# Label sums by matmul, gates in token order and outputs accumulated in PSUM, in a four-layer sequence kernel

### What is the reference?

```
L0: keep the 64 largest keys r**(1/mean(x)) of each sequence; x = x * mask
L1: x = x + g_msa * (attention(ln(x)) @ Wo + bo)         # 16 heads of 8, gates g from silu(c) @ Wc + bc
    x = x + g_mlp * (gelu(ln(x) @ W1 + b1) @ W2 + b2)
L2: self = [x, cond] @ W_self.T + b_self
    for d in 0, 1:                                       # d = 1: adjacency transposed
        A    = adj (first 20 keys);  edge = A.sum(-1) > 0;  bias = A @ w_bias + b_bias
        out += gat(self, where(edge, q.k, -9e15) + bias)  # 16 heads
    x = x + relu(self + out)
L3: x = x + attention(film(rms(x))) ; x = x + gelu(film(rms(x)) @ w1 + b1) @ w2 + b2
```

### What was edited?

The adjacency is loaded transposed (key and label on partitions, 352 rows in three groups), converted to float on ScalarE, and summed on TensorE by a block matrix of `w_bias` and of ones; VectorE then has two operations for each pair of chunks and one transpose, and ScalarE copies the result to the places of the scores. Gates are computed with sequences on partitions, spread over the tokens by 32 small transfers, and the layer-1 outputs are accumulated in token order on top of their bias (a bf16 matmul with the bias split in three parts). The relation's sums are accumulated in PSUM. The dummies in two places become fewer, the order of the loads changes, and all `TURNS` are new.

```diff
-        adjs = sb("adjs", [P, NT, S * NL], I32)
+        adjs = [pr2[g][:, :, :, :, :].bitcast(I32).rearrange("p i g r k -> p (i g r k)") for g in range(len(GROUPS))]
...
+            for g, n in enumerate(GROUPS):
+                sp.dma_start(adjs[g][0:n, :], adjT[P * g:P * g + n, :]).then_inc(ld_adj[g], 16)
...
+            sp.wait_ge(gates_done, 1)
+            for b in range(B):
+                sp.dma_start(gates[S * (b % BT):S * (b % BT) + S, b // BT, :],
+                             gaten[b:b + 1, :].unsqueeze(1).to_broadcast([1, S, 2 * D])).then_inc(ld_own[b // CB], 16)
...
+            for g, n in enumerate(GROUPS):
+                act.wait_ge(ld_adj[g], 16)
+                act.activation(adjf[g][0:n, :], adjs[g][0:n, :], ACT.Copy).then_inc(adj_float, 1)
...
                 elif name == "zero":
                     act.memzero(vb[1][i][:, :, :, :, 0:R * DH])
+                    act.wait_ge(edge_mm, 1)
+                    act.wait_ge(biasb_done, 1)
                     act.memzero(pr2[i][:, :, :, :, NONGT:])
...
+                elif name == "edge":
+                    act.wait_ge(edge_in, 3)
+                    src = edges[S * i:S * i + S, :, :, :].rearrange("p a (g b2) s -> p a g b2 s", b2=2)
+                    for b2 in range(2):
+                        for j2 in range(2):
+                            at = S * (2 * j2 + b2)
+                            last = act.activation(edgeb[i][at:at + S, :, :, :], src[:, :, :, b2, :], ACT.Copy)
+                    last.then_inc(edge_done, 1)
...
-            def edge_bias(part, c):
+            def edge_bias(part):
+                half, r = part // 2, 2 * S * (part // 2)
+                if part in (0, 2):
+                    dve.wait_ge(edge_mm, 1)
+                    at[half]["noedge"] = step(
+                        dve.tensor_scalar(noedge[:, half, :], edge_sum[half][2 * S:P, :], 0.0, NEG,
+                                          ALU.is_le, ALU.mult))
+                elif part in (1, 3):
...
+                    dve.scalar_tensor_tensor(
+                        out=edges[r:r + 2 * S, 1, :, :].rearrange("p b s -> p (b s)"),
+                        in0=edge_sum[half][0:2 * S, :], scalar=colof("bedge")[0:2 * S, :], in1=noedge[:, half, :],
+                        op0=ALU.add, op1=ALU.add).then_inc(edge_in, 1)
                 else:
+                    dve.wait_ge(edge_in, 2)
+                    dve.transpose(edges[:, 0, :, :].rearrange("p b s -> p (b s)"),
+                                  edges[:, 1, :, :].rearrange("p b s -> p (b s)")).then_inc(edge_in, 1)
...
             def gate(m, c):
+                at[c]["gated"] = step(
+                    dve.tensor_tensor(xm[c][:, :].rearrange("p (t d) -> p t d", d=D),
+                                      b_lo[c].rearrange("p (t d) -> p t d", d=D),
+                                      gates[:, T * c:T * c + T, D * m:D * m + D], ALU.mult))
+            def add_gated(c):
+                dve.wait_ge(dve_step, at[c]["gated"])
+                dve.tensor_tensor(xres[c][:, :, :], xm[c][:, :].rearrange("p (t d) -> p t d", d=D),
+                                  xres[c][:, :, :], ALU.add).then_inc(x_ready[c], 1)
...
-                elif (name, i) == ("rel", 0):
+                elif name == "rel":
                     dve.wait_ge(turned[c], turned_at["self"])
-                    dve.wait_ge(pool_did[c], pool_at["both"])
...
+                    dve.scalar_tensor_tensor(out=xres[c][:, :, :], in0=a_lo[c].rearrange("p (t d) -> p t d", d=D),
+                                             scalar=0.0, in1=xres[c][:, :, :], op0=ALU.max, op1=ALU.add)\
                         .then_inc(x_ready[c], 1)
...
-            keep_clock(b_lo[3], 6)
+            keep_clock(b_lo[3], 4)
...
+            def bias_rows(dst, k):
+                pe.matmul(dst.rearrange("p (t d) -> p t d", d=D), onesb[:, :],
+                          biasb[:, k, :].unsqueeze(1).to_broadcast([PARTS * B, T, D]), start=True, stop=False)
+            def mlp_down(m, i, c):
                 w = (w1of, w3of)[m]
+                pe.wait_ge(gelu_done[c], MLP * m + max(i + 1, 2))
+                if i == 0:
+                    bias_rows(b_lo[c], m + 1)
+                for t in range(T):
+                    last = pe.matmul(b_lo[c][:, P * t:P * t + P], hid[c][:, i, P * t:P * t + P],
+                                     w("w2", i), start=False, stop=((i, t) == (MLP - 1, T - 1)))
...
+                elif name == "edge":
+                    rows = GROUPS[i]
+                    if i == 0:
+                        pe.wait_ge(ld_wblk, 16)
+                    pe.wait_ge(adj_float, i + 1)
+                    for cc in CH:
+                        even = S * (1 - cc % 2)
+                        last = pe.matmul(edge_sum[cc // 2], wblk[0:rows, i, even:even + P],
+                                         adjf[i][0:rows, CW * cc:CW * cc + CW],
+                                         start=(i == 0 and cc % 2 == 0),
+                                         stop=(i == len(GROUPS) - 1 and cc % 2 == 1))
...
-                elif name in ("res0", "res1"):
-                    pe.wait_ge(side[c], side_at["gate" + name[-1]])
-                    turn(a_lo[c], lambda t: xm[c][:, P * t:P * t + P], c).then_inc(turned[c], 1)
...
+                elif (name, i) == ("rel", 0):
                     pe.wait_ge(y_done[c], 5)
+                    pe.wait_ge(pool_did[c], pool_at["bout"])
+                    pe.matmul(a_lo[c], ident, y[0][c][:, :, :, :, :].rearrange("p t h j d -> p (t h j d)"),
+                              start=True, stop=False)
+                    for t in range(T):
+                        pe.matmul(a_lo[c][:, P * t:P * t + P], xm[c][:, P * t:P * t + P], ident,
+                                  start=False, stop=False)
+                elif (name, i) == ("rel", 1):
+                    pe.wait_ge(y_done[c], 6)
+                    pe.matmul(a_lo[c], ident, y[1][c][:, :, :, :, :].rearrange("p t h j d -> p (t h j d)"),
+                              start=False, stop=True).then_inc(turned[c], 1)
```

More of the change, by code:

```diff
@@ L79 @@
             ("rowsum", 0), ("v1", 0), ("v2", 0), *_parts("soft1", PAIRS + 2), *_parts("values1", 2),
-            *_parts("soft2", PAIRS + 2), *_parts("values2", 2), *_parts("rel", 2),
+            *_parts("soft2", PAIRS + 2), *_parts("values2", 2), ("rel", 0),
             *_parts("stats2", 2), ("apply2", 0), *_parts("mod2", 2), ("v3", 0), *_parts("score3", 6), ("res2", 0),
             *_parts("stats3", 2), ("apply3", 0), *_parts("mod3", 2), ("res3", 0)],
-    "pool": [("rstd0", 0), *_parts("v0", 4), ("rstd1", 0), *_parts("v1", 4), *_parts("v2", 2), ("ysum", 0), ("ysum", 1), ("rstd2", 0), ("rstd3", 0), ("b2", 0)],
+    "pool": [("rstd0", 0), *_parts("v0", 4), ("rstd1", 0), *_parts("v1", 4), *_parts("v2", 2), ("ysum", 0), ("rstd2", 0), ("rstd3", 0)],
 }
[L87 to L90, removed]
+SHARED = {"pe": [("edge", 0), ("edge", 1), ("edge", 2)],
+          "act": [("last", 0), ("films", 0), *_parts("selT", PARTS), *_parts("zero", NC), *_parts("edge", NC)],
+          "dve": [*_parts("edge", 5), ("qself", 0)],
+          "pool": [*_parts("bias", PARTS), ("bout", 0), ("bvp", 0), *_parts("flags", NC)]}
 TURNS = {
[9 rows of a table removed]
+    "pe": "320s10ss21 0002312120 0111332200 3001010113 3221022130 0020332301 0001311013 0020111220 0102232023 "
+            "0103213311 3211003231 3211223013 3223110203 3022230033 2321313012 0010001133 2220331221 0330021021 "
+            "2211223333 1033211112 2023200013 3320300100 1121132211 2221312233 2333333",
+    "act": "sssssss000 1211220010 0313011322 2213330230 00ss3101s1 0s12200022 s01330s101 3312101312 1003222033 "
+            "3222113331 0120020233 2331111200 2220333311 2212033000 3111212223 333",
+    "dve": "2020203302 31011301s2 s2s1s10ss0 3220131001 1213003220 0100130303 0221111133 1212002220 3232333313 "
+            "1001220003 0231311210 1021300030 2223213010 3030011012 0210332222 3330010102 3201101202 1233121030 "
+            "2032301110 3012132121 2322121123 2313211323 3322333333 1203",
+    "pool": "ss02ss3s10 0011022112 203s333s12 300011ss00 1220221320 3331013322 113203123",
 }
@@ L136, with build @@
 MEMBERS = BT * (NT - 1)
-def build(nc, x, cond, condT, adj, cols, w1, w2, w3, consts, selT_d, rows, wb, out):
+def build(nc, x, cond, condT, adjT, wblk_d, cols, w1, w2, w3, consts, selT_d, rows, brows, out):
     ctx = ExitStack()
@@ L224, in build @@
         pr2 = per_chunk("pr2", [P, PAIRS, G, R, S])
+        adjf = [pr2[g][:, :, :, :, :].rearrange("p i g r k -> p (i g r k)") for g in range(len(GROUPS))]
+        adjs = [pr2[g][:, :, :, :, :].bitcast(I32).rearrange("p i g r k -> p (i g r k)") for g in range(len(GROUPS))]
+        brest = pr2[3][0:1, :, :, :, :].rearrange("k i g r s -> k i (g r s)")[:, :, 0:3 * D]
         mx = per_chunk("mx", [P, PAIRS, G * R])
@@ L355, in _ @@
             pool.wait_ge(ld_cols, 16)
[L356 to L361, removed]
```

(83 more changed lines are left out.)

209 lines of the change are left out of this document (103 added, 106 removed), and 9 rows, old and new, of the table TURNS.

### Where does the old version spend its time?

One profiled execution on the slowest core, in us unless ns is written; L12 is line 12 of the kernel. 1 busy time (PEld: TensorE's weight loads), 2 busy tenths in 40 slices (PEclk: granted clock), 3 DMA queues, 4 the chain that ended last, 5 costly groups with the idle time before them and its releaser, 6 DMA issues.

```text
span 151.6 us, 5523 instructions
## 1 busy us (share of the span) xinstructions
PE 131.8 (87%) x2190; PEld 104.5 (69%) x2190; DVE 127.2 (84%) x439; ACT 97.7 (64%) x208; POOL 69.3 (46%) x228
## 2 busy tenths in 40 slices
PE   7999779988879999999999898977954888989992
PEld 4789548766656777878877676755843666767982
DVE  0388699999999795897998899999999999999521
ACT  2594599999866784588879397744633124784440
POOL 3066341887784210177034885884485232030620
PEclk9999975899999999999999999999998579999999
DMA  5999600000000000001100211011000000000004
GB/s 145 273 369 344 251 6 2 2 4 0 4 4 4 0 4 0 0 2 13 9 0 4 15 16 15 7 15 11 4 6 0 4 0 0 0 6 0 0 0 138
DMA packets 13337, 6.37 MB, mean 42 GB/s; under 512 B 9408, under 2 KB 12640, under 8 KB 13184
## 3 DMA queue, kind: packets, MB, share of 16 engines
q1 hardware_dynamic: 12576, 5.73, 13.6%
q10 hardware_dynamic: 736, 0.30, 0.7%
HBM read 5.24 MB, written 0.52 MB: 38 GB/s over the span
## 4 chain that ended last, share of the span: by engine, by line
DVE 46%; PE 35%; ACT 14%; issue 3%; POOL 0%; DVEq 0%; ACTq 0%; POOLq 0%
PE bank L1023 7%; DVE pr L734 6%; PE bank L890 6%; DVE mx L730 5%; ACT kx L480 4%; PE bank L1036 4%; DVE y L754 4%; DVE pr L722 3%; PE bank L1031 3%; PE bank L883 3%; DVE st L651 2%; DVE rs L750 2%; DVE p L801 2%; PE bank L900 2%; ACT selTb L540 2%
## 5 line engine op out<-in xcount | busy, mean ns | idle before, releaser
L397 POOL COPY vb<-vS 32x64 f32<-32x64 f32 x160 | 40.3, 252 | 26.7 <-DVE vS L698 17.5
L376 POOL TENSOR_TENSOR rstd<-var,half 128x2 f32<-128x2 f32 x16 | 11.3, 708 | 29.6 <-DVE var L663 17.0
L480 ACT ACTIVATE kx<-bank,kbias,cst 128x160 f32<-128x160 f32 (+1 forms) x48 | 21.1, 531 | 0.0
L500 ACT ACTIVATE pr<-bank,col 128x256 f32<-128x256 f32 x32 | 13.6, 474 | 7.7 <-PE bank L1023 7.5
L494 ACT ACTIVATE kx<-bank 128x512 f32<-128x512 f32 x24 | 14.0, 602 | 5.9 <-PE bank L994 5.7
L490 ACT ACTIVATE pr<-pr 128x320 f32<-128x320 f32 (+1 forms) x24 | 12.3, 531 | 7.7 <-DVE pr L734 7.5
L994 PE MATMUL bank<-cst,pr 128*128 128x128 f32 x96 | 14.8, 285 | 2.2 <-ACT pr L490 1.5
L981 PE MATMUL bank<-kx,qT 32*32 32x80 f32 (+1 forms) x768 | 13.0, 247 | 2.4 <-ACT kx L480 1.6
L470 ACT ACTIVATE qT<-bank,bqs 128x256 f32<-128x256 f32 x16 | 7.6, 476 | 10.4 <-PE bank L951 10.3
L994 PEld LDWEIGHTS bank<-cst,pr 128*128 128x128 f32 x96 | 11.0, 144 | 4.1 <-ACT pr L490 1.8
L981 PEld LDWEIGHTS bank<-kx,qT 32*32 32x32 f32 x768 | 9.2, 103 | 6.1 <-issue 3.0
(11 more groups left out here) (169 smaller groups left out, 322.9 us busy)
## 6 DMA issues: line engine op xcount, KB each, us to landing
adjs<-in_adj SPq DMA_DIRECT2D x1, 1408.0 KB, 11.1
w3s<-in_w SPq DMA_DIRECT2D x1, 1024.0 KB, 7.9
w1s<-in_w SPq DMA_DIRECT2D x1, 768.0 KB, 9.0
w2s<-in_w SPq DMA_DIRECT2D x1, 512.0 KB, 9.8
vb<-vS SPq DMA_DIRECT2D x32, 8.0 KB, 1.9
out<-xres SPq DMA_DIRECT2D x4, 128.0 KB, 1.9
w1s<-in_w SPq DMA_DIRECT2D x1, 384.0 KB, 5.9
xin<-in_x SPq DMA_DIRECT2D x2, 128.0 KB, 2.8
```

The costliest lines, as they stand in the source:

```text
L397: pool.tensor_copy(*value_block(int(name[-1]), c, i, r)).then_inc(vb_pool[c], 1)
L480: last = act.activation(kx[i][c][:, :, r, 0:kn], b_hi[c][:, 0:CB * kn].rearrange("p (b k) -> p b k", k=kn), ACT.Identity, bias=kbias[:, a, ...
L500: act.activation(hid[c][:, i, :], quarter[(i + 2) % 4][c], ACT.Gelu, bias=colof(name, i)).then_inc(gelu_done[c], 1)
```

### How fast was the old version?

| what | value |
|---|---|
| median of 3 runs | 153.84 us (153.71 to 154.24) |
| the profiled execution: its own time, its span | 153.44 us, 151.6 us |
| busy: TensorE, VectorE, ScalarE, GpSimd | 131.8, 127.2, 97.7, 69.3 us |
| chain that ended last: VectorE, TensorE, ScalarE | 46%, 35%, 14% |
| granted TensorE clock, mean of the span | 0.955 |
| VectorE, label work (L579 3.5, L582 3.5, L585 3.5, L588 0.8, L590 1.0, L597 4.3, L600 1.2) | 17.8 us |
| VectorE, one residual add 128x256 (L772) | 0.416 us |
| VectorE, relation (L844, L848) | 1.7 + 1.7 us |
| TensorE, gate turns (L883 from `xm`, 40 to 85 us) | 3.2 us |
| TensorE, one bf16 matmul 96 rows by 256 (L1090) | 0.274 us |
| TensorE, dummies ahead of the mask (L890) | 9.2 us |

### What was predicted before the run?

TensorE was taken to become the limit from 14 to 70 us, with VectorE still setting the pace behind that. 153.84 - 2 (first stage) - 1.7 (relation) - 0.5 (last outputs) = 149.6 us, range 145.0 to 153.6.

### Did it help?

Run time went down by 0.92%.

| | before | after |
|---|---|---|
| median, 13 runs each | 153.81 us | 152.21 us |
| ratio after / before | | 0.9908, 95% interval 0.9882 to 0.9935 |
| profiled execution: time, span | 153.44 us, 151.6 us | 151.82 us, 150.0 us |
| granted TensorE clock, mean of the span | 0.955 | 1.0 |
| busy TensorE, VectorE, ScalarE | 131.8, 127.2, 97.7 us | 133.3, 112.5, 105.8 us |

The kernel became faster, by 0.9% or about 1.4 us, a third of the 4.2 us forecast. In the profiled executions VectorE was relieved of 14.7 us of busy time, and the clock of TensorE no longer fell; nearly all of this relief did not reach the end. Executions scatter, and some are slower at a lower clock: the ratios here use the faster ones of each kernel, and the profiled ones of three experiments (no bias matmuls, before without label work, before with dummies) were slower ones.

The account below looks back on a forecast made before the run.

Parts of the forecast that it names:

- the first part: 14 to 70 us, three engines sharing the load: forecast to win 2 us, TensorE eating most of what VectorE frees.
- keeps room: ScalarE, 14 to 70 us, busy 43.8 of 56 us: takes sixteen label copies (7.6 us) and three conversions and still has room.
- The case that the prediction made against itself: First projections delayed 6.9 us less 2 idle, ScalarE's queue behind them, only 3 us come back: 155.8 us; slower given 0.18.
- TensorE as the limit that eats VectorE's relief: 14 to 70 us: VectorE loses 17.8 us of label passes, but TensorE becomes the limit, leaving a 2 us gain.
- The terms for TensorE: Twelve label matmuls 6.9 us, eight bias matmuls 2.2, gate turns lost 3.2: net 5.9 us more on TensorE.
- some 2 us of dummies dropped or covered: TensorE, 14 to 70 us: dummy work set, with 5.5 us idle and clock gains, against its net 5.9 us of new work.
- The last two terms: Behind 70 us, VectorE setting the pace: shorter relation step gives 1.7 us, accumulating the last outputs early about 0.5.
- the second term: Behind 70 us: accumulating the last outputs as each hidden part arrives gives about 0.5 us.
- up to 2.6 us for the low clock: TensorE's granted clock of 0.78 up to 26 us: at most 2.6 us to win back (0.22 of 12 us).

### Why was the prediction too large?

The forecast was 4.2 us: 2 from the first 70 us and 2.2 behind them. Measured in one profiled execution of each kernel, the change lost 1.78 us up to the first exponentials of layer 2 (76 us into the run) and won 3.37 behind them. So the first part fell 3.8 us short, and the second gave 1.2 us more than forecast; that the kernel became faster at all is owed to the second.

**The main cause: the label sums left VectorE, but their way back to the layout of the scores was put on ScalarE, which had no room for it in layer 1's second half.** From 50 to 76 us ScalarE was busy 25.38 of 26 us after the change, 19.25 before. The sixteen copies of 0.413 us, 6.6 in all, stand in that stretch, in line ahead of a gelu and a copy for which TensorE then waited 0.27 and 0.60 us. The stretch from the first gelu to the exponentials of layer 2 became 2.19 us longer, 24.36 to 26.55 us. With four copies instead of sixteen it took 24.98 us, and the whole kernel had a ratio to the kernel before of 0.9831 (0.9757 to 0.9904) instead of 0.9908 (0.9882 to 0.9935), intervals that overlap; with the copies doubled the stretch took 31.40 us and the ratio was 1.0413 (1.0363 to 1.0463), far outside. So twelve of the copies explain 1.6 of the 2.2 us. What holds the rest is open: the four copies left, a clearing of buffers that moved into this stretch (1.7 us on ScalarE), and TensorE, which then has no gap, were not told apart. With the twelve bias matmuls left out of the changed kernel the stretch stayed at 26.56, so TensorE's own work was not what it waited for.

**The step that failed** was that ScalarE "keeps room" from 14 to 70 us, and with it the 2 us that this part was to win. The copies were priced on the safe side: 7.6 us, and they took 6.6. But they were set against 56 us of all, of which ScalarE was busy 43.8, and not against the 15 us from 55 to 70 in which nearly all of them come: there 10.16 were taken already, and with 6.6 more there is no room left (14.77 of 15 busy).

**A second term was put at nothing: the new order of the work ahead of the first projections.** The first exponentials came 1.73 us later. The case that the prediction made against itself, that the label matmuls delay the first projections and ScalarE's queue stands behind them, named this delay, but not its whole cause. With 8 of the 12 label matmuls left out the first exponentials came no earlier (34.91 us against 34.71). In both traces TensorE turns (transposes) the normalised inputs of three chunks instead of two before the first projection, and the third turn waits for VectorE until 25.09 and 25.27 us; the first projection started at 25.36 and 25.76 us, and at 22.01 before the change. The label matmuls come on top where the clock is low: with all twelve, a run with a granted clock of 0.66 from 16 to 26 us had its first exponentials at 36.26 us. These are readings of one trace each; no run had the old order back. The stretch between the first exponentials and the first gelu won 2.14 us, so the 1.73 us and the 1.57 that the twelve copies cost make 3.3 of the 3.8 us by which this part fell short.

**TensorE as the limit that eats VectorE's relief**: borne out for the kernel before, of second rank in the changed one, where ScalarE came first. With the label work left out and nothing else changed, the old kernel gained 1.8% (1.1 to 2.6%; by the medians 0.8%) for 14.1 us of VectorE's busy time, and TensorE had no gap from 50 to 76 us; with dummies in TensorE's gaps leaving it out changed nothing that could be measured (ratios 1.0055 and 1.0060). The terms for TensorE were mis-sized. The 12 label matmuls took 5.6 us and not 6.9. A bias matmul held the next one up by 0.11 to 0.12 us and not by the 0.27 of its duration. And of the "some 2 us of dummies dropped or covered" 0.7 were dropped (9.2 to 8.5 us): the dummies became fewer in one place, six to four, and not in two.

**The last two terms**, 1.7 us for the relation with one VectorE operation a chunk and 0.5 for accumulating the last outputs early, were too small. From the exponentials of layer 2 to the gelu of layer 3 the change won 2.46 us; all six kernels with the new order there took 51.5 to 51.7 us, the four with the old one 52.7 to 54.9. How much of it is the relation, the new order or the clock, which was 0.77 between 115 and 130 us before and 1.00 after, the runs don't separate: the old kernel with dummies, without label work and with a clock of 1.00 in that stretch took 52.65. The last stretch took 20.42 to 20.45 us in four kernels with the old order and 19.17 to 19.52 in six with the new, so the second term is 0.9 and not 0.5.

**The clock.** The forecast allowed up to 2.6 us for the low clock between 14 and 26 us. It did rise there, from 0.78 to 1.00, and the first exponentials came later all the same. Over the span the mean clock rose from 0.955 to 1.0. What that was worth is not shown: the old kernel with twenty dummies in its gaps had a clock of 0.989 in most runs and took 0.6% longer (0.2 to 1.0%), so a clock bought with added matmuls did not pay.

### What carries over to other kernels?

When work is moved off the busiest engine, follow it to the last copy, and weigh each piece against the busy share of its new engine in the very stretch where its place in the queue is, not over the whole stage. A result that is needed late should not stand in an in-order queue ahead of work that is needed now: the label copies were needed at 74 us and stood from 58 us on among the gelus. Measure first what the relief alone can bring, by leaving the work out: here 14.1 us less on VectorE was worth 2.8 us by the ratio (1.7 to 4.0), 1.25 by the medians and nothing measurable with dummies, before any new work was paid for. When an order of work is new as well, look for what the first result now stands behind.

### What did the runs show of the hardware?

What a ScalarE copy takes hardly depended on its partitions. With one copy of 128 partitions by 256 columns a chunk in place of four of 32 by 256, one took 446 ns; the four took 413 ns each. The group of the kernel with few copies, 50 to 76 us:

```profile
L590 ACT ACTIVATE edgeb<-edges 128x256 f32<-128x256 f32 x4 | 1.8, 446 | 0.0
```

So splitting a layout change over partition blocks multiplied its price by almost four. The Trainium skill, page "VectorE: DVE Perf Modes", section "The TRN2 errata — SBUF-src ops pay a fixed extra latency per instruction", prices a ScalarE copy from SBUF to SBUF as a fixed 224 cycles at 1.2 GHz and the elements of the free dimension divided by a perf-mode multiplier. With a multiplier of 1 an estimate by that page is (224 + 256) / 1.2 = 400 ns for each of these forms, and the trace agrees within 12%.

A kernel with less work for TensorE ran at a lower clock and took longer. With 8 of the 12 label matmuls left out the mean clock was 0.955 to 0.977 in all ten runs, against 0.978 to 1.000 in the thirteen of the changed kernel, and it took 1.5% longer (ratios to the kernel before 1.0058 and 0.9908). What made the clock fall is open. In its profiled execution the granted clock went from 1.00 to 0.50 (1.2 of 2.4 GHz) at 18 us, after TensorE had been busy 0.77 of the 2 us from 14 to 16, and in an execution with all label matmuls but no bias matmuls it did the same after 0.87 of 2 us; both gaps stand ahead of the label matmuls. In the changed kernel's profiled execution TensorE had no such gap there, and the clock stayed at 1.00.

The duration of a short matmul is not what it takes from TensorE. Between matmuls without a gap the next one started 0.11 to 0.12 us after a bf16 matmul of 96 rows by 256 columns, whose duration stands as 0.27 us. Leaving six of them out shortened a run of matmuls without a wait from 22.61 to 22.33 us.

The 32 transfers that spread the gates kept the DMA engines 78% busy from 26 to 40 us at only 45 GB/s, where the kernel before had them 1% busy. No wait for the gates stands in the trace.
